# Row sums of attention: VectorE adds two key tiles first, and two steps share one group of matmuls

**Profile.** The page is one execution under the profiler, slowest core; times in us unless marked ns, Lnnn a source line. Parts: engine busy times, 40 slices in busy tenths (PEclk is TensorE's granted clock), DMA queues, the critical chain, the costliest instruction groups (busy, mean ns, idle before and its releaser), DMA issues.

```text
span 1230.6 us, 28817 instructions; the slowest of 8 cores (1218.8 to 1230.6 us)
## 1 busy us (share of the span) xinstructions
PE 1144.3 (93%) x9038; PEld 444.0 (36%) x9038; DVE 699.1 (57%) x1239; ACT 740.6 (60%) x937; POOL 533.1 (43%) x794
## 2 busy tenths in 40 slices
PE   4779988988999999999999999999999989999997
PEld 2334433333333333333333333333333333333343
DVE  6674777765556356445535654457555555455465
ACT  3352233556677677677667556576777757776711
POOL 5623654246146224504612626435718162625352
PEclk9799999999999999999999999999999989999999
DMA  9979657796366357537534655645665573637142
GB/s 281 327 247 295 174 145 165 197 240 143 110 159 187 104 154 199 139 111 186 158 105 117 176 125 181 179 125 149 187 190 133 193 225 110 208 97 239 29 153 86
DMA packets 206760, 206.93 MB, mean 168 GB/s; under 512 B 127251, under 2 KB 171795, under 8 KB 206614
## 3 DMA queue, kind: packets, MB, share of 16 engines
q1 hardware_dynamic: 198560, 200.85, 58.9%
q10 hardware_dynamic: 8054, 4.25, 1.2%
HBM read 117.23 MB, written 66.85 MB: 150 GB/s over the span
## 4 chain that ended last, share of the span: by engine, by line
PE 76%; DVE 9%; issue 6%; DMA 3%; ACT 2%; SPq 2%; POOL 1%; DVEq 0%; ACTq 0%; POOLq 0%
PE PS L1103 48%; PE PS L1022 11%; PE PS L1045 11%; PE PS L1053 5%; DVE BNS L1183 2%; PE PS L1167 1%; DMA ATT<-wte 1%; DVE VST L1265 1%; DMA XC<-x 1%; DVE PT L1290 1%; DVE QKS L1254 1%; DVE XC L1239 1%; ACT PT L1394 1%; SPq L954 1%; DVE XN L1212 1%
## 5 line engine op out<-in xcount | busy, mean ns | idle before, releaser
L1394 ACT ACTIVATE PT<-PS,MB 128x1024 bf16<-128x1024 f32 (+3 forms) x428 | 401.5, 989 | 147.0 <-PE PS L1022 146.3
L867 POOL TENSOR_TENSOR SQ<-QKS 128x256 bf16<-128x256 bf16 x256 | 166.2, 672 | 237.2 <-DVE QKS L1254 200.5
L1103 PE MATMUL PS<-XT,WQKV 128*128 128x512 bf16 x1024 | 243.8, 384 | 6.5 <-DVE QKS L1254 4.2
L1103 PE MATMUL PS<-WF,XT 128*128 128x512 bf16 x1024 | 247.2, 386 | 2.7 <-DVE VST L1265 1.2
L1394 ACT ACTIVATE ATT<-PS,MB 128x1024 bf16<-128x1024 f32 x212 | 193.8, 965 | 65.1 <-PE PS L1022 64.8
L881 POOL TENSOR_TENSOR OTT<-OS,RR 128x256 bf16<-128x256 f32 x124 | 89.4, 742 | 321.4 <-ACT RR L1405 321.4
L1022 PE MATMUL PS<-ATT 64*128 64x512 bf16 (+3 forms) x1280 | 182.0, 353 | 4.4 <-ACT PT L1394 3.3
L837 POOL TENSOR_TENSOR XC<-XC,BF 128x256 f32<-128x256 f32 x192 | 137.2, 747 | 58.2 <-DVE XN L1212 58.2
L1103 PEld LDWEIGHTS PS<-XT,WQKV 128*128 128x128 bf16 x1024 | 92.3, 98 | 138.8 <-issue 44.5
L1103 PEld LDWEIGHTS PS<-WF,XT 128*128 128x128 bf16 x1024 | 92.7, 99 | 135.0 <-issue 43.0
L1103 PE MATMUL PS<-WQKV,XT 128*128 128x512 bf16 x512 | 123.7, 381 | 8.2 <-DVE VST L1265 7.0
(11 more groups left out here) (107 smaller groups left out, 1072.8 us busy)
## 6 DMA issues: line engine op xcount, KB each, us to landing
XC<-x SPq DMA_DIRECT2D x30, 512.0 KB, 7.0
x1d<-XC SPq DMA_DIRECT2D x30, 512.0 KB, 5.1
XC<-x1d SPq DMA_DIRECT2D x18, 512.0 KB, 7.1
out<-XC SPq DMA_DIRECT2D x18, 512.0 KB, 3.4
ATT<-qd SPq DMA_DIRECT2D x64, 128.0 KB, 4.0
ATT<-kd SPq DMA_DIRECT2D x16, 512.0 KB, 5.4
ATT<-vd SPq DMA_DIRECT2D x16, 512.0 KB, 6.3
od<-OTT SPq DMA_DIRECT2D x62, 128.0 KB, 2.8
```

Of the source, the lines that this page charges most:

```text
L867: i = e.tensor_tensor(SQ[:, m % 8, f], q[:, f], q[:, f], ALU.mult)
L1103: m = e.matmul(sbank(en), a, b, start=(dc == 0), stop=(dc == DCN - 1))
L1394: e.activation(ptile(k)[:, 2 * m:2 * m + 2, off:512], PS[:, S_BANK + 2 * m:S_BANK + 2 * m + 2, off:512], AF.Exp, bias=MB[:, u // HPN, hp % ...
```

**Starting point.**

| | us |
|---|---|
| time, median of 3 runs | 1229.4 (1227.41 to 1357.74) |
| span of the profiled execution, slowest core | 1230.6 |
| TensorE (PE) busy | 1144.3 (93%) |
| VectorE (DVE) busy | 699.1 (57%) |
| ScalarE (ACT) busy | 740.6 (60%) |
| GpSimd (POOL) busy | 533.1 (43%) |
| TensorE's share of the chain that ended last | 76% |

**Reference program.**

```python
x = x + 0.5 * ffn(layernorm(x))       # two products 1024x1024, gated
x = x + attn(layernorm(x))            # the part that the change touches
x = x + 0.5 * ffn(layernorm(x))

# attn: 16 heads of 64, T = 2048, causal
att = einsum('bhqd,bhkd->bhqk', q, k) * scale
att = where(tril, att, -inf)
att = softmax(att)                    # exp(att) / row sum of exp(att)
y   = einsum('bhqk,bhkd->bhqd', att, v)
```

**Change tried.** In steps without a diagonal block, VectorE adds the exponentials of the step's two key tiles (entry "ps", 128x1024 bf16) into a buffer PSB of four slots. The four row-sum matmuls of such a step are left out; once per two steps, `sums` sends four matmuls that read the two steps' added tiles, ahead of the next values that TensorE takes. Steps with a diagonal block keep their four row sums, now without `start` in units that have steps of the other kind. ScalarE also waits for the addition before it writes over a tile of exponentials, and VectorE for the sums before it writes over a slot of PSB. The scratch area of dynamic DMAs is set to 4096.

```diff
+def is_full(k):
+    return 0 <= k < NQUAD and QUADS[k][3] < 4 * QUADS[k][1]
...
         if is_diag(k - 1):
             out.append(("mk", k - 1))
+        if is_full(k - 1):
+            out.append(("ps", k - 1))
...
-    nc = bass.Bass("TRN2", target_bir_lowering=False)
+    nc = bass.Bass("TRN2", target_bir_lowering=False, dynamic_dma_scratch_size=4096)
...
+        PSB = sb("PSB", [128, 4, 2, 512], BF16)
...
+                if is_full(k):
+                    i.then_inc(p_pv, 1)
+                    return
                 for m in range(2):
                     off = k_off(c, j + m)
                     for h in range(2):
...
                         i = e.matmul(PS[32 * g:32 * g + 32, D_BANK, off:512], ONES[:, 0:32],
                                      ptile(k)[:, 2 * m + h, off:512],
-                                     start=(j == 0 and (m == 0 or c > 0)),
+                                     start=(j == 0 and c == 0 and m == 0),
                                      stop=(j + m >= end - (1 if c else 0)))
...
+            def sums(k):
+
+                e.wait_ge(v_ps, FULL[k + 1])
+                for h in range(2):
+                    for q in (k - 1, k):
+                        g = 2 * h + q % 2
+                        i = e.matmul(PS[32 * g:32 * g + 32, D_BANK, :], ONES[:, 0:32], PSB[:, FULL[q] % 4, h, :],
+                                     start=(QUADS[k - 1][3] == 0), stop=False)
+                i.then_inc(p_ds, 1)
...
                     if k < NQUAD:
                         scores(k)
+                    if late and valued(k):
+                        sums(late.pop())
                     for v in valued(k):
                         values(v)
+                    if is_full(valued(k)[-1] if valued(k) else -1):
+                        late.append(valued(k)[-1])
...
+                elif kind == "ps":
+                    k = en[1]
+                    e.wait_ge(a_ex, 2 * k + 2)
+                    if FULL[k] >= 4:
+                        e.wait_ge(p_ds, FULL[k] // 2 - 1)
+                    p = ptile(k)
+                    e.tensor_tensor(PSB[:, FULL[k] % 4, :, :], p[:, 0:2, :], p[:, 2:4, :], ALU.add).then_inc(v_ps, 1)
...
                         if k > LAG:
                             e.wait_ge(p_pv, k - LAG)
+                        if k > LAG and FULL[k - LAG]:
+                            e.wait_ge(v_ps, FULL[k - LAG])
```

More of the change, by code:

```diff
@@ L63, in is_diag @@
     return 0 <= k < NQUAD and DIAG[k + 1] > DIAG[k]
+def is_full(k):
+    return 0 <= k < NQUAD and QUADS[k][3] < 4 * QUADS[k][1]
+FULL = [0] * (NQUAD + 1)
+for _k in range(NQUAD):
+    FULL[_k + 1] = FULL[_k] + is_full(_k)
 def k_off(c, j):
@@ L679, in build_program @@
         p_pv = sem("p_values")
+        p_ds = sem("p_sums")
         v_ch = sem("v_chain")
@@ L686, in build_program @@
         v_mk = sem("v_mask")
+        v_ps = sem("v_pairsum")
         v_oe = sem("v_oevac")
@@ L1044, in values @@
                     for g in range(4):
-                        e.matmul(PS[32 * g:32 * g + 32, O_BANK, off:512],
-                                 vv[:, v + 32 * g:v + 32 * g + 32], ptile(k)[:, 2 * m + g // 2, off:512],
-                                 start=(j + m == 0), stop=(j + m == end))
+                        i = e.matmul(PS[32 * g:32 * g + 32, O_BANK, off:512],
+                                     vv[:, v + 32 * g:v + 32 * g + 32], ptile(k)[:, 2 * m + g // 2, off:512],
+                                     start=(j + m == 0), stop=(j + m == end))
+                if is_full(k):
+                    i.then_inc(p_pv, 1)
+                    return
                 for m in range(2):
@@ L1054, in values @@
                                      ptile(k)[:, 2 * m + h, off:512],
-                                     start=(j == 0 and (m == 0 or c > 0)),
+                                     start=(j == 0 and c == 0 and m == 0),
                                      stop=(j + m >= end - (1 if c else 0)))
                 i.then_inc(p_pv, 1)
+            def sums(k):
[6 more added lines that the diff above has]
+                i.then_inc(p_ds, 1)
             done = {}
+            late = []
             def product(en, upto):
```

**After the run.** The kernel needs nearly the same time, 0.48% less.

The changed kernel takes 1222.5 us (median of 20 runs, 1218.8 us the fastest) against 1229.35 us before (20 runs): a ratio of 0.9952 with an interval of 0.9937 to 0.9967, so about 6 us less, not the 14 us that were forecast. The profiled execution has a span of 1219.2 us. A few runs were disturbed, with the cores of one die or both at a lower granted clock and the time longer (1368 us in one of these 20, 1308 us in one of the four of the last but one experiment): the ratios leave them out, the medians do not.

A forecast was written before the change was run, and what follows sets the result against it. TensorE was taken as the limit in the attention stretch, busy 58 to 59 us of every 60. From 1229 us, 21 saved on TensorE and 7 of added waits gave 1215 us, range 1205 to 1233.

The forecast's parts named there:

- a saving of 21 us on TensorE: Attention row sums: each of 96 pairs of steps sends one group of four matmuls fewer, 0.22 us each, 21 us less.
- 7 us of new waits behind VectorE's additions: Masks and shared-bank evictions queue behind the additions, so TensorE's 23 us of waits for VectorE grow some 30%, 7 us.
- three waits of TensorE for VectorE: TensorE's waits before the change: 9.3 us at masked values, 8.2 at bank evictions, 5.4 at the reciprocal broadcast, 23 together.
- its 5.4 us for the broadcast: TensorE's wait for VectorE at the reciprocal broadcast before the change, 5.4 us, expected to grow by some 30%.
- The wait for masks: TensorE's wait for VectorE at masked values, 9.3 us before the change, expected to grow by some 30%.
- strongest way to the other side: Additions over 1.1 us before most evictions exhaust two banks' slack: 192 at 0.15 us or more, 29 us; about 1237 us.
- ScalarE's new wait: ScalarE's wait for sums three steps back, claimed to be free.
- VectorE's total: 192 additions of 1.0 to 1.2 us, 190 to 230 us, take VectorE from 699 to about 900 us busy.

The follow-up runs named there:

- the last but one experiment: Changed kernel with plain DMA copies, 48 of the 192 additions, at units' last copies, put off by one step: 1209.4 us, 0.9809 of the kernel before.

**Why the prediction was wrong.**

The direction was right and the size was not: 14 us less were forecast, and 6 to 7 us came. The forecast set a saving of 21 us on TensorE against 7 us of new waits behind VectorE's additions. In the runs that separate the two, the gain without the additions' length was 17.8 us and the additions cost 10.4 us: the cost was put 3.4 us too low, and the gain 3.2 us too high. Some of the 17.8 us is luck, as told below, so the forecast was further off than its sum.

The main cause of the small gain is the cost of the additions, over half of the saving, and nearly all of it arises at one place. In the step in which a unit's results are copied out, VectorE's queue holds the copies of the unit's denominators and values, then the new addition, and only then the eviction of the PSUM bank that TensorE needs next, for the broadcast of denominators. With these 48 additions of 192 put off by one step, all else the same, the kernel took 1209.4 us instead of 1220.2 us.

These runs have plain DMA copies instead of transposing ones. "Idle" is TensorE's idle time on average of the six cores whose records are whole (1 to 5 and 7), in us, ahead of the broadcast and in all:

| kernel, with plain copies | time | idle ahead of the broadcast | idle in all |
|---|---|---|---|
| before the change | 1227.6 | 12.1 | 76.3 |
| changed | 1220.2 | 21.0 | 86.4 |
| changed, additions of 16 of 512 columns | 1209.8 | 13.5 | 76.0 |
| changed, 48 additions put off by one step | 1209.4 | 11.9 | 77.1 |
| before the change, with the additions alone | 1234.8 | 20.5 | 82.1 |

**The cost of the additions was put as a flat growth, and that is the step that failed.** The forecast took three waits of TensorE for VectorE, 23 us together, and let them grow by 30%, 7 us. It had already read the main one too small: its 5.4 us for the broadcast are the part that ended with evictions of values, and the whole idle time there was 12.8 us. And the waits did not grow evenly. The wait for masks was to grow and fell, from 9.3 to 1.0 us in the profiled cores (7.2 to 1.0 on core 1); most of that was one mask per core that took 5 us beside GpSimd in the kernel before, cost TensorE some 4 us, and did not come up in the changed kernel. For the forecast that is luck, and no effect of fewer row sums: with the additions alone and all row sums as before, these long masks are gone too. Why they go is open; no run changes only that. On average of the six cores the waits for masks fell from 9.6 to 2.2 us (with the additions alone to 5.2), so the additions cost more than the times show. The waits for evictions at the large products moved little: 8.2 to 8.5 us for the values, and for keys and queries 4.0 to 4.5 us on average of the six cores with plain copies. The broadcast took most of the growth: TensorE's idle time ahead of it rose from 12.8 to 20.6 us in the profiled cores and from 12.1 to 21.0 us in the table, and it fell back when the additions were narrowed or put off.

**TensorE's saving was put too high.** The forecast took 96 groups of four concurrent row-sum matmuls at 0.22 us, 21 us. With the additions cut to 16 of 512 columns, so that TensorE's work stayed and VectorE's nearly vanished, the kernel took 17.8 us less than the kernel before. The price of a group holds: from the start of the last matmul ahead of it, a visit of TensorE to attention with four scores, sixteen value matmuls and eight row sums, all of 512 columns, took 2.26 us to the next product in the median, and 1.86 us without the row sums, 0.40 us for two groups. TensorE's busy time fell by about 17 us on average of the six cores (1139 to 1123 us), not by 21; why is open. Its idle time in all stayed level (76.3 and 76.0 us), but only because two things cancel: the waits for exponentials at the scores grew from 3.8 to 8.0 us (4.3 us with the additions alone, so it comes with TensorE's shorter visits), which the forecast left out, and the waits for masks fell by 6.6 us, most of it the luck told above.

**Why there.** Three quarters of the additions cost nothing measurable: with the rest moved, the kernel was as fast (1209.4 us) as with additions of 16 columns (1209.8 us). At a unit's end VectorE has no gap for one. It waits for the last row sums, copies for 0.69 and 0.68 us, and must then empty, in 0.74 us, the bank of a product that is complete by then; TensorE fills the next product in eight matmuls (1.7 us) and wants the first bank for the broadcast. In one such place the eviction began 1.20 us after the start of the copies before the change and 2.31 us after it with an addition of 1.18 us between; TensorE idled 0.86 us. The Trainium skill, page "PSUM — Partial Sum Buffer", section "Engine vs sequencer instructions", says that VectorE's queue is strictly first in, first out; this trace agrees, as the eviction was ready and began only after the addition (the product's matmuls ended at 290.87 us, the eviction began at 292.46 us). The forecast had this mechanism as its strongest way to the other side, an addition that exhausts the slack of two banks; it expected it, if at all, at most evictions, and it came at 48 places, for 10.8 us or 0.22 us each.

**Three rivals fall.** That the shorter visits only wait for ScalarE: the additions alone, with TensorE's work as before, made the kernel slower by about 7 us, and the narrowed ones gave 17.8 us. That the additions slow everything alike by sharing memory with GpSimd: GpSimd's busy time does rise, from 533 to 576 us, but the kernel with the additions put off has 584 us and is the fastest at full width; the sharing makes the additions longer where they stand, as the last section shows. That ScalarE's new wait costs it, which the forecast put at nothing: on core 1 ScalarE waited 4.4 us for additions in the changed kernel and 6.8 us with 48 of them put off, and the latter was the faster by 10.8 us.

**VectorE's total was put too high, and that did not help.** An addition was estimated at 1.0 to 1.2 us, from a mean of 0.63 us for the masks that the few masks of 3 to 5 us and those beside GpSimd had raised (the median was 0.43 us), and takes 0.83 us on average, 68% of the span busy instead of three quarters. The price was set by where 48 additions stand, not by the sum of 192.

**What to carry to other kernels.**

Work moved to an engine with idle time is free only where that engine has a gap: look in the timeline for the steps in which its queue already holds a chain that another engine waits for, and place the new instruction behind that chain. Here one step of delay, for a result that nobody needs for two more steps, was worth 10.8 us, more than the 7.5 us that the change itself brought between the same kernels. Compare the longest single waits too: one of 4 us that comes or goes unforeseen is over half of what was gained here. In a forecast, price the waits place by place, each with its whole idle time and not with its largest row, instead of letting all of them grow by one percentage.

**What the runs showed of the hardware.**

The same addition, of two tiles of exponentials in SBUF (128x1024 bf16), has two prices. All 192 additions of the changed kernel on core 1 (PT and ATT are the two buffers of exponentials; minimum, median and longest in ns):

```profile
L1330 DVE TENSOR_TENSOR PSB<-PT x133: 674/692/1254, 236.8 to 1152.3; 128x1024 bf16<-128x1024 bf16 x133
L1330 DVE TENSOR_TENSOR PSB<-ATT x59: 674/692/1189, 240.4 to 1155.4; 128x1024 bf16<-128x1024 bf16 x59
```

Sorted by what GpSimd did meanwhile, the 88 additions with next to no GpSimd operation beside them took 0.68 us in the median, none over 0.69; the 82 that ran wholly beside one took 1.07 us (tiles of PT) and 1.13 us (tiles of ATT). The masks, 128x512 products of two inputs in SBUF, do the same, 0.42 against 0.72 to 0.80 us. VectorE's copies out of PSUM do not: the denominators' took 0.69 us and the evictions of keys and queries 0.75 us in the median, alone or wholly beside GpSimd. GpSimd pays too: its product of 128x256 (tile SQ) took 722 ns on average after the change and 672 before. The Trainium skill, page "GPSIMD Engine Reference", section "Specifications", says that GpSimd and VectorE share their SBUF interfaces and contend when VectorE reads two inputs from SBUF; these rows agree, and put the price at some 60% of an addition. The addition of 1.18 us at the unit's end told above is one of the dear ones.

The price can be far higher. In the kernel before, on core 6, a mask (128x512, alone 0.42 us) that began 0.35 us after GpSimd had started eight products one behind the other took 4.98 us: it ended at 1004.90 us, 0.3 us after GpSimd's run of 5.05 us. Every one of the eight cores has such a mask, of 4.9 to 5.0 us, at that place in the order of entries. It shows as the longest wait of 4.0 us among TensorE's waits for masks, which makes a total of nine waits a poor thing to scale.
